# Top-2 gate chain of a Mamba and mixture-of-experts kernel: twelve VectorE links through PSUM, the rest on ScalarE and GpSimd

### What is the reference?

```python
xn = _layernorm(x)
# mamba branch
h = xn @ fc1_w.T + fc1_b
xc, z = jnp.split(h @ in_proj_w.T, 2, axis=-1)
u = silu(causal_conv4(xc, conv_w) + conv_b)
dt_low, Bm, Cm = jnp.split(u @ x_proj_w.T, [dt_rank, dt_rank + d_state], axis=-1)
dt = softplus(dt_low @ dt_proj_w.T + dt_proj_b)
# per time step: hstate = exp(dt * A) * hstate + (dt * u) * B;  y = sum_n hstate * C
y = (ys + u * D) * silu(z)
mamba = (y @ out_proj_w.T) @ fc2_w.T + fc2_b
# expert branch
gates = softmax(xn @ Wg + bg, axis=-1)
topk_gates, topk_idx = jax.lax.top_k(gates, 2)
topk_gates = topk_gates / jnp.sum(topk_gates, axis=1, keepdims=True)
moe = sum over the two of (xn @ We[e] + be[e]) * topk_gates
out = x + mamba + moe
```

### What does the change do?

The gate chain on VectorE goes from nineteen links to twelve, and its intermediate tiles move from SBUF into the PSUM bank that already holds the transposed logits (job LOGIT_TURN). The bias of the gate is added by ScalarE when it copies the logits, before the transpose. The links stand at other places: Q_LINK counts half steps, an even number is ahead of the scan of step q = number/2 and an odd one behind it, so that the first eleven lie at steps 32 to 37 and the reciprocal at step 47. ScalarE makes e2 = exp(l2 - l1) with four activations of one column each and 1 + e2 with a fifth, at step 43. GpSimd makes the last three products and sums at steps 50 to 52. The bank of the logits is now given back after the eleventh link (GATE_BANK), where before the first link released it. The wait of ScalarE's decays for the step sizes is also cut: at the first steps of each half they wait for their own quarter of dt, where before the first decay of the chunk waited for all four.

```diff
--- before.py
+++ after.py
@@ -57,9 +57,9 @@
 Q_EDGE = (17, 18, 19, 20, 21)
 Q_EDGE_ADD = 25
 Q_SILU = 29
-Q_TOP2 = tuple(range(32, 45))
-Q_E2 = 48
-Q_SHARE = (50, 51, 52, 53, 54, 55)
+Q_LINK = (65, 66, 67, 68, 69, 70, 71, 72, 73, 74, 75, 94)
+Q_GATE_POOL = 30 + 20
+Q_E2 = 30 + 13
 Q_STATS = (24, 25, 26, 27)
 Q_AGGR = 31
 Q_NORM = 32
@@ -177,7 +177,7 @@
         b_out_at = sb("b_out_at", [P, DM])
         b_out = b_out_at[G0:G0 + NE + 1, :]
         w_gate = sb("w_gate", [P, 2, KT, NE], F32R)
-        b_gate = sb("b_gate", [P, TB, NE])
+        b_gate = sb("b_gate", [P, 1])
         prio = sb("prio", [P, 1, NE])
         cw = sb("cw", [P, DT, TAPS])
         cb = sb("cb", [P, DT])
@@ -254,6 +254,7 @@
         ln_chain = sem("ln_chain")
         norm_chain = sem("norm_chain")
         gate_chain = sem("gate_chain")
+        gates_set = sem("gates_set")
         e2_ready = sem("e2_ready")
         front_filled = sem("front_filled")
         side_filled = sem("side_filled")
@@ -297,7 +298,7 @@
         out_ready = sem("out_ready")
 
 
-        N_LOADS = 18 + KT + TB
+        N_LOADS = 18 + KT + 1
         N_MEMSETS = 6 + NE
         N_CONSTS = N_MEMSETS + 2
 
@@ -376,7 +377,8 @@
         N_CONV = DT * HIST
         N_EDGE = len(Q_EDGE) + 1
         N_NORM = 4 + TB
-        N_GATE = len(Q_TOP2) + len(Q_SHARE)
+        N_GATE, N_TOP2, GATE_BANK = 12, 7, 11
+        N_GT = 1
 
 
         def moe_added_at(ck, i, j):
@@ -399,7 +401,7 @@
             kind, k = job
             return {
                 XNT: (xnL_ready, f.count(KT, k + 1)), XC: (conv_chain, f.count(N_CONV, HIST * (k + 1))),
-                LOGIT: (logit_ready, f.count(1, 1)), LOGIT_TURN: (gate_chain, f.count(N_GATE, 1)), XDBL: (xdL_ready, f.count(1, 1)),
+                LOGIT: (logit_ready, f.count(1, 1)), LOGIT_TURN: (gate_chain, f.count(N_GATE, GATE_BANK)), XDBL: (xdL_ready, f.count(1, 1)),
                 BC: (bc_ready, f.count(1, 1)), DELTA: (dt_ready, f.count(DT, k + 1)),
                 DUT: (duT_ready, f.count(2, k + 1)),
             }[kind]
@@ -506,8 +508,7 @@
             ]
             for k in range(KT):
                 loads.append((s_exp[k].rearrange("p (e o) -> p e o", o=DM), We[:, k * P:(k + 1) * P, :].rearrange("e p o -> p e o")))
-            for t in range(TB):
-                loads.append((b_gate[:, t, :], bg.rearrange("(a n) -> a n", a=1).to_broadcast((P, NE))))
+            loads.append((b_gate[0:NE, :], bg.rearrange("(n a) -> n a", a=1)))
             assert len(loads) == N_LOADS
 
             def load_x(g):
@@ -694,6 +695,22 @@
                 apart(pool, passed)
                 pool.tensor_scalar(xb[:, XB_SLOT[m], t, :], duT[:, t, half * HD:(half + 1) * HD], bc[:, ck.part, t, n:n + 1],
                                    1.0, ALU.mult, ALU.mult).then_inc(xb_pool, 1)
+
+            def join_gates(f, link):
+
+                k1, k2 = (gw[:, i, :, :] for i in range(2))
+                e2, share = (gs[:, i, :].unsqueeze(2).to_broadcast([P, TB, NE]) for i in (4, 6))
+                if link == 0:
+                    pool.wait_ge(gate_chain, f.count(N_GATE, N_GATE))
+                    pool.tensor_tensor(k2, k2, e2, ALU.mult).then_inc(gates_set, 1)
+                elif link == 1:
+                    pool.wait_ge(gates_set, f.count(3, 1))
+                    pool.tensor_tensor(k1, k1, k2, ALU.add).then_inc(gates_set, 1)
+                else:
+
+                    wait(pool, gT_ready, f.count(N_GT, -N_GT))
+                    pool.wait_ge(gates_set, f.count(3, 2))
+                    pool.tensor_tensor(gates[:, f.part, :, 0:NE], k1, share, ALU.mult).then_inc(gates_set, 1)
 
             def save_state(ck, pair):
 
@@ -724,6 +741,8 @@
                     if has_front:
                         if q in Q_EDGE:
                             edge_part(f, Q_EDGE.index(q))
+                        if Q_GATE_POOL <= q < Q_GATE_POOL + 3:
+                            join_gates(f, q - Q_GATE_POOL)
                         if q == Q_EDGE_ADD:
                             edge_add(f)
                         for k in range(DT):
@@ -777,13 +796,17 @@
                                        scale=cw[:, k, HIST:HIST + 1], bias=ub[:, 0, k:k + 1]).then_inc(xc_ready, 1)
                 if q == Q_LOGIT[-1] + 3:
                     bank = take(f, (LOGIT, 0))
-                    act.copy(logitT[:], bank[0:NE, :]).then_inc(logit_ready, 1)
+                    act.activation(logitT, bank[0:NE, :], ACT.Identity, bias=b_gate[0:NE, :]).then_inc(logit_ready, 1)
                 if q == Q_SILU:
                     act.wait_ge(edge_chain, f.count(N_EDGE, N_EDGE))
                     act.activation(u[:, f.part, :, :], u[:, f.part, :, :], ACT.Silu).then_inc(u_ready, 1)
                 if q == Q_E2:
-                    act.wait_ge(gate_chain, f.count(N_GATE, len(Q_TOP2)))
-                    act.activation(gs[:, 4, :], gs[:, 3, :], ACT.Exp).then_inc(e2_ready, 1)
+                    act.wait_ge(gate_chain, f.count(N_GATE, N_TOP2))
+                    for t in range(TB):
+                        act.activation(gs[:, 4, t:t + 1], gs[:, 0, t:t + 1], ACT.Exp, bias=gs[:, 2, t:t + 1],
+                                       scale=-1.0).then_inc(e2_ready, 1)
+                    act.wait_ge(e2_ready, f.count(TB + 1, TB))
+                    act.activation(gs[:, 5, :], gs[:, 4, :], ACT.Identity, bias=gates[:, 0, 0, NE:NE + 1]).then_inc(e2_ready, 1)
                 if q == Q_XD[-1] + 3:
                     bank = take(f, (XDBL, 0))
                     wait(act, c_stored, f.count(16))
@@ -850,8 +873,8 @@
 
                 m, kk = q // HK, q % HK
                 k, n = m // NSTATE * HK + kk, m % NSTATE
-                if q == 0:
-                    act.wait_ge(dt_ready, ck.count(DT, DT))
+                if m % NSTATE == 0:
+                    act.wait_ge(dt_ready, ck.count(DT, k + 1))
 
                 wait(act, scan_done, ck.count(STEPS, q - DT + 1))
                 act.activation(dA[:, q % DT, :], dt[:, ck.part, k, :], ACT.Exp, scale=A[:, k, n:n + 1]).then_inc(dA_ready, 1)
@@ -915,51 +938,47 @@
                     for t in range(TB):
                         dve.bn_aggr(mv[:, t, :], stat[:, t, :]).then_inc(ln_chain, 1)
 
-            def top2(f, q):
-
-
-                if q not in Q_TOP2 + Q_SHARE:
-                    return
-                n = (Q_TOP2 + Q_SHARE).index(q)
-
-                def wide_of(col):
-                    return gs[:, col, :].unsqueeze(2).to_broadcast([P, TB, NE])
-
-                lg, eq, r, k1, l2, k2 = (gw[:, i, :, :] for i in range(6))
-                if n == 0:
+            def top2(f, link):
+
+
+                bank = bank_of((LOGIT_TURN, 0))
+                lg, eq, r, l2 = (bank[:, i * TB * NE:(i + 1) * TB * NE].rearrange("p (t e) -> p t e", t=TB) for i in range(4))
+                k1, k2 = (gw[:, i, :, :] for i in range(2))
+                best, first, second, total, share = (gs[:, i, :] for i in (0, 1, 2, 5, 6))
+                order = prio[:].to_broadcast([P, TB, NE])
+
+                def each(col):
+                    return col.unsqueeze(2).to_broadcast([P, TB, NE])
+
+                if link == 0:
                     dve.wait_ge(front_filled, front_count(f, (LOGIT_TURN, 0)))
-                    wait(dve, e2_ready, f.count(1))
-                wait(dve, gate_chain, f.count(N_GATE, n))
-                if n == len(Q_TOP2):
-                    dve.wait_ge(e2_ready, f.count(1, 1))
-                if n == N_GATE - 1:
-
-                    wait(dve, gT_ready, f.count(1, -1))
-                logits = bank_of((LOGIT_TURN, 0))[:, 0:TB * NE].rearrange("p (t e) -> p t e", t=TB)
-                links = (
-                    lambda: dve.tensor_tensor(lg, logits, b_gate[:], ALU.add),
-                    lambda: dve.tensor_reduce(gs[:, 0, :], lg, AX_X, ALU.max),
-                    lambda: dve.tensor_tensor(eq, lg, wide_of(0), ALU.is_equal),
-                    lambda: dve.tensor_tensor(r, eq, prio[:].to_broadcast([P, TB, NE]), ALU.mult),
-                    lambda: dve.tensor_reduce(gs[:, 1, :], r, AX_X, ALU.max),
-                    lambda: dve.tensor_tensor(k1, r, wide_of(1), ALU.is_equal),
-                    lambda: dve.scalar_tensor_tensor(l2, k1, -BIG, lg, ALU.mult, ALU.add),
-                    lambda: dve.tensor_reduce(gs[:, 2, :], l2, AX_X, ALU.max),
-                    lambda: dve.tensor_tensor(eq, l2, wide_of(2), ALU.is_equal),
-                    lambda: dve.tensor_tensor(r, eq, prio[:].to_broadcast([P, TB, NE]), ALU.mult),
-                    lambda: dve.tensor_reduce(gs[:, 1, :], r, AX_X, ALU.max),
-                    lambda: dve.tensor_tensor(k2, r, wide_of(1), ALU.is_equal),
-                    lambda: dve.tensor_tensor(gs[:, 3, :], gs[:, 2, :], gs[:, 0, :], ALU.subtract),
-
-                    lambda: dve.tensor_scalar(gs[:, 5, :], gs[:, 4, :], 1.0, None, ALU.add),
-                    lambda: dve.reciprocal(gs[:, 6, :], gs[:, 5, :]),
```

(45 more changed lines are left out.)

### What did one profiled run look like?

The page is one execution under the profiler, slowest core; times in us unless marked ns, Lnnn a source line. Parts: engine busy times, 40 slices in busy tenths (PEclk is TensorE's granted clock), DMA queues, the critical chain, the costliest instruction groups (busy, mean ns, idle before and its releaser), DMA issues.

```text
span 4030.0 us, 92878 instructions
## 1 busy us (share of the span) xinstructions
PE 3707.4 (92%) x24616; PEld 3072.4 (76%) x24616; DVE 3691.7 (92%) x4936; ACT 3305.2 (82%) x6297; POOL 3657.7 (91%) x4442
## 2 busy tenths in 40 slices
PE   4899999999999999999999999999999999999998
PEld 2777777777777777777777777777777777777777
DVE  2999999999999999999999999999999999999996
ACT  2988888888888887888878888888888888888885
POOL 1899999999999999999999999998999999999997
PEclk8999999999999999999999999999999999999999
DMA  2222222222222222223222222222222222222222
GB/s 68 74 80 84 86 86 80 87 78 86 84 82 87 79 84 83 87 79 88 80 83 85 83 85 81 81 86 84 80 88 79 86 84 85 82 83 81 80 83 66
DMA packets 210661, 331.03 MB, mean 82 GB/s; under 512 B 25449, under 2 KB 78194, under 8 KB 210082
## 3 DMA queue, kind: packets, MB, share of 16 engines
q1 hardware_dynamic: 210082, 324.37, 26.2%
HBM read 306.46 MB, written 17.83 MB: 80 GB/s over the span
## 4 chain that ended last, share of the span: by engine, by line
PE 58%; issue 15%; POOL 11%; DVE 10%; ACT 3%; DVEq 1%; POOLq 0%; SPq 0%; DMA 0%; ACTq 0%
PE ps_j L1108 26%; PE ps_x L1226 16%; PE ps_a L1237 13%; POOL prod L681 6%; DVE h L1050 5%; POOL xb L695 2%; PE ps_j L1197 2%; DVE u L978 1%; POOL wide L666 1%; DVE xnT L996 1%; DVE acc L1038 1%; POOL dt L659 1%; ACT dA L857 1%; ACT xb L834 1%; POOL state L704 1%
## 5 line engine op out<-in xcount | busy, mean ns | idle before, releaser
L681 POOL TENSOR_TENSOR prod<-h,c_wide 128x512 f32<-128x512 f32 x2048 | 2638.6, 1293 | 249.6 <-DVE h L1050 164.0
L1050 DVE TENSOR_TENSOR_SCAN h<-dA,state,ps_x 128x512 f32<-128x512 f32 x2048 | 2586.5, 1270 | 232.8 <-PE ps_x L1226 148.7
L857 ACT ACTIVATE dA<-dt,A 128x512 f32<-128x512 f32 x2048 | 1468.0, 717 | 146.8 <-DVE h L1050 126.3
L834 ACT ACTIVATE xb<-duT,bc 128x256 f32<-128x256 f32 x3072 | 1431.5, 499 | 110.6 <-PE ps_x L1226 108.9
L1226 PE MATMUL ps_x<-ident,xb 128*128 128x128 f32 x8192 | 1255.8, 276 | 161.8 <-DVE h L1050 72.9
L1226 PEld LDWEIGHTS ps_x<-ident,xb 128*128 128x128 f32 x8192 | 975.8, 141 | 549.1 <-issue 194.5
L1237 PE MATMUL ps_a<-ident,prod 128*128 128x128 f32 x8192 | 1210.2, 273 | 25.3 <-ACT yT L847 24.6
L1237 PEld LDWEIGHTS ps_a<-ident,prod 128*128 128x128 f32 x8192 | 954.8, 141 | 32.0 <-issue 31.2
L1108 PE MATMUL ps_j<-w_exp,xnT 128*128 128x512 f32 x3072 | 924.1, 417 | 0.8 <-ACT duT L820 0.8
L1108 PEld LDWEIGHTS ps_j<-w_exp,xnT 128*128 128x128 f32 x3072 | 520.6, 190 | 67.6 <-ACT duT L820 1.1
L1108 PE MATMUL ps_j<-xnT,w_xz 128*128 128x512 f32 x1536 | 482.8, 423 | 22.7 <-DVE xnT L996 20.3
(11 more groups left out here) (125 smaller groups left out, 2533.0 us busy)
## 6 DMA issues: line engine op xcount, KB each, us to landing
c_wide<-c_rows SPq DMA_DIRECT2D x1024, 256.0 KB, 3.1
xin<-in_L_attn_x_dram SPq DMA_DIRECT2D x32, 512.0 KB, 4.8
acc<-in_L_attn_x_dram SPq DMA_DIRECT2D x32, 512.0 KB, 4.2
out_dram<-acc SPq DMA_DIRECT2D x128, 128.0 KB, 1.7
h<-in_L_attn_in_proj_w_dram SPq DMA_DIRECT2D x1, 1024.0 KB
dt<-in_L_ffn_We_dram SPq DMA_DIRECT2D x1, 1024.0 KB
u<-in_L_ffn_We_dram SPq DMA_DIRECT2D x1, 1024.0 KB
c_rows<-small SPq DMA_DIRECT2D x32, 32.0 KB, 2.6
```

Of the source, the lines that this page charges most:

```text
L681: pool.tensor_tensor(prod[:, PROD_SLOT[i], :], h[:, m % H_SLOTS, kk, :], c_wide[:, C_SLOT[m], :], ALU.mult).then_inc(prod_ready, 1)
L834: act.activation(xb[:, XB_SLOT[m], t, :], duT[:, t, half * HD:(half + 1) * HD], ACT.Identity, scale=bc[:, ck.part, t, n:n + 1]).then_inc(x ...
L857: act.activation(dA[:, q % DT, :], dt[:, ck.part, k, :], ACT.Exp, scale=A[:, k, n:n + 1]).then_inc(dA_ready, 1)
L1050: dve.tensor_tensor_scan(h[:, m % H_SLOTS, kk, :], dA[:, q % DT, :], ps_x[X_SLOT[q]][:], state[:, slot_before(ck), n, k:k + 1], ALU.mult, ...
```

### What were the times without the change?

| | before |
|---|---|
| time, median of 3 runs | 4034.13 us |
| profiled execution, its own time | 4031.79 us |
| span of the profiled execution | 4030.0 us |
| granted TensorE clock, mean | 0.992 |
| busy: TensorE (matmul) | 3707.4 us, 92% |
| busy: VectorE | 3691.7 us, 92% |
| busy: GpSimd | 3657.7 us, 91% |
| busy: ScalarE | 3305.2 us, 82% |
| the scan (L1050), 2048 of them | 2586.5 us, 1270 ns each |
| GpSimd's product with C (L681), 2048 of them | 2638.6 us, 1293 ns each |
| nineteen VectorE groups of the gate chain (L940 to L959), summed | 268 us, 8.4 us per chunk |
| idle time of VectorE before the scan | 232.8 us, 148.7 of it ended by TensorE's ps_x |
| idle time of GpSimd before its product | 249.6 us, 164.0 of it ended by the scan |

### Faster or slower?

Slower: a run takes 1.8% more time than it did.

The changed kernel took 4103.47 us (4098.72 to 4105.19, 4 runs) against 4031.78 us of the kernel before on the same chip (the three runs of the table of before and a fourth): a ratio of 1.0176, 95% interval 1.0158 to 1.0194. It is slower by about 72 us, or 2.2 us per chunk.

What follows compares the result with a forecast made beforehand. It took VectorE, GpSimd and TensorE as all nearly full over the 62 us gate chain. About 1.1 us given back less 0.7 us of GpSimd work made net 0.4 us per chunk, some 13 us: 4020 us, range 3980 to 4048.

Steps and rivals of the forecast that it cites:

- What VectorE would save: Gate chain on VectorE: twelve links at 0.16 us instead of 8.4 us per chunk, about 6.4 us per chunk, 206 us over 32 chunks.
- a VectorE that no longer lags: The 62 us of the gate chain: GpSimd's idle time and TensorE's waits for scans give back about 1.1 us per chunk.
- The weaker wait of the decays: First decays of a chunk on ScalarE: the weaker wait buys nothing visible.
- ScalarE's five activations: ScalarE, busy for 22.78 of 32 us: the prediction counted four small added activations, 0.8 us.
- the three GpSimd products: GpSimd's fullest stretch: three products of about 0.24 us each add 0.7 us per chunk, 23 us in all.
- holding the bank of the logits until the eleventh link: B transpose at step 38 waits for the eleventh link at step 37: under 0.3 us, counted inside the range.
- The strongest other way: GpSimd sets the pace, VectorE's freed time turns idle: plus 0.5 us net per chunk, 4050 us; chance of slower 0.24.

### Why was the prediction wrong?

**The outcome.** The changed kernel took 4103.47 us instead of 4031.78 because three side effects of the rewrite each lengthened the path, while the 148 us of VectorE work that it saved shortened it by 7 us at the most: a longer stop of VectorE at the head of the hardware loop (with the head moved by sixteen empty instructions the span fell by 36.8 us, from 4096.9 to 4060.1), a bank that TensorE had to wait for (22.4 us of span, when the waiting job was put one step later), and three small products on a full GpSimd (23.5 us, when they were put back on VectorE). With all three undone the kernel took 4016.89 us against 4026.42 of before. By the medians of the runs, each against the kernel before of its own series, the three are worth 36.8, 24.5 and 19.9 us.

**What VectorE would save: right.** The prediction said about 6.4 us per chunk, 206 us in all, from links of 1.0 us that would become 0.16 us. The links did fall to 0.165 to 0.20 us; the first product with prio, a small table of tie-break ranks, from 1041 to 176 ns. By the sum of the groups the chain went from 268 to 69 us, a saving of 199. The busy time of the engine fell by 148 us only, as in the records an instruction overlaps its neighbours by about 0.1 us and a sum of means counts that twice. The Trainium skill, in "SBUF — State Buffer", section "SBUF: two separate sides", states that VectorE with two SBUF inputs and GpSimd share a port pair that one of them holds for its whole instruction; the trace agrees, since the same product took 1041 ns with both inputs in SBUF, beside GpSimd products of 1.29 us, and 176 ns with one in PSUM.

**That a VectorE that no longer lags would give back 1.1 us per chunk: wrong, and this step gave the prediction its sign.** With the three products added to the kernel before, steps 48 to 59 took 23.86 and 23.61 us in the first and second chunk of a turn. With the same products in the changed kernel, its head moved and its bank free, they took 23.86 and 24.00, though VectorE was busy for only 20.64 us there instead of 22.68. With the products back on VectorE as well they took 23.21 and 23.19 us against 23.22 and 23.08 before: nothing for the freed time. Steps 32 to 47 came to 28.85 us in both chunks against 28.87 and 29.12. The 100% busy VectorE of steps 48 to 63 was not what set their length; GpSimd, busy for 29.26 of 29.60 us, was. The prediction counted some two us per chunk in which GpSimd idles as a wait for a lagging VectorE. The waits of GpSimd that the profile of before lists in steps 32 to 59 make 0.95 us per chunk, and they end with TensorE's transposes of the C products (ps_a), as here:

```profile
2012.64 1.28 POOL L681 TENSOR_TENSOR prod<-h,c_wide 128x512 f32<-128x512 f32 x1 [0.99 <-PE ps_a L1237]
```

With all three costs undone they are 0.97 us. The waits of TensorE's weight loads for scans, which the prediction counted too, did not fall either: 173.7 us in all before, 200.5 with everything undone. And the chain that ended last before the change had only 10% of VectorE in it. Of the 9.5 us that the kernel with everything undone is faster, 6 come from its loop head: the time from scan to scan over the branch is 3.58 us instead of 4.04, 13 times. In the profiled executions steps 4 to 31 and 32 to 47 took 2.7 and 4.1 us less in all over the 28 chunks of the mean, and that is the most that the freed time can have brought. Left open is a shift inside steps 32 to 37, which in the changed kernel became 0.47 us longer in the first chunk of a turn and 0.29 us shorter in the second. With the products back on VectorE 0.12 us of the first were left (10.56 us against 10.44). The weaker wait of the decays and ScalarE's five activations were not tried by themselves; in the kernel with everything undone they are in place and cost nothing that shows.

**That the three GpSimd products cost 0.7 us per chunk: right.** Alone in the kernel before they added 20.1 us, 0.63 us per chunk. Taken back out of the changed kernel they were worth 23.5 us of span. The prediction had them in the sum, but set against a gain that wasn't there.

**That holding the bank of the logits until the eleventh link costs under 0.3 us per chunk: wrong in size.** The hold alone, put into the kernel before, made TensorE wait 14.1 us in all and the time rise by 15.7 us, 0.5 us per chunk. In the changed kernel with its loop head moved, the free bank took 1.35 us off steps 38 and 39 in the first chunk of a turn and 0.18 in the second. At full clock the first figure is 0.86 us; the rest is four stretches at half the clock. The reason is the order in which TensorE takes its work: the B transposes stand ahead of other jobs of step 38 in one program, so everything behind them is late too. The trace of before showed the wait beforehand. The B transposes started at 2007.33 us and the VectorE instruction at the place of the new eleventh link, 2007.49 us, ended 0.16 us later: 0.32 us of wait at the least.

**The loop head: missed.** The prediction didn't mention it, and it is the largest of the three. After a branch back VectorE stood still for 4.20 us instead of 2.61. The head of the loop had moved to another place in VectorE's stream of instructions, as the rewrite had taken instructions out ahead of the loop too. That the body isn't at fault is shown by the kernel with sixteen empty instructions ahead of the loop, in which the same body pauses for 3.62 us from scan to scan instead of 5.90. That the stops are fetches of instructions is the likely reading of the records: transfers of 8192 bytes of instructions land 1.4 to 1.6 and 3.9 to 4.2 us after each branch of the changed kernel, 1.3 to 1.7 us before VectorE goes on, but the records do not say for which engine. The Trainium skill, in "Runtime: NRT & Kernel Launch", section "Instruction fetch mechanics", states that a taken branch can force a fetch of its target before the engine goes on, and that instructions are fetched in fixed blocks. The trace agrees with both as far as it goes: before, one stop of about 3.3 us behind each branch; in the changed kernel one of 2.9 us, and a second of 2.3 us three recorded instructions later.

**The clock: missed too.** Some pauses of TensorE cost more than their own length. Granted was 0.50 (1.2 GHz) in stretches of 3.4 us, five behind pauses of 2.2 to 2.8 us at the branch back and six behind the wait of 1.0 us for the bank, and the steps in them took 1.0 to 1.7 us longer. With the head moved the five were gone, 6 us, which is why that brought 36.8 us and not the 30 us of the pauses alone. The last four at the bank, 6.6 us, went when it was free.

**The strongest other way.** It was put at 4050 us, from the GpSimd products and the bank hold without any gain. Its own terms, 0.7 and 0.2 us, make 0.9 us per chunk and so 29 us, 4063 us; the 0.5 us that it was given do not follow from them. Those two, undone in the changed kernel, were worth 46 us. That path to a slower kernel was the right one and a slower kernel had only 0.24; what it lacked was the loop head, the true size of the hold and the clock.

### What carries over to other kernels?

Where two engines are at 99 to 100%, one of them can set the pace alone, and freeing the other then gives nothing, as here. Before such a change, look for the waits that the freed engine ends, and do not pay for it with work on the other full one. When scratch moves into a shared buffer, price the hold by when the next user comes in its own program order, and by all that stands behind it. In a kernel with a hardware loop, compare the pause at the branch back before and after any change of code on an engine of the path: here sixteen empty instructions ahead of the loop were worth 37 us, more than half of what the change had cost.

### What did the runs show of the hardware?

- The pause of an engine at a loop's branch depends on what stands ahead of the loop: VectorE's mean scan-to-scan time over the branch was 5.90 us in the changed kernel, and 3.62 with the same body behind sixteen empty instructions. In the kernel before it was 4.04.
- Most steps of this program repeat to about 0.01 us from chunk to chunk, and nearly all to 0.03, as long as the granted clock stays at 1.00. So a difference of 0.2 us in one step can be placed from one trace each.
- Pauses of 1.0 to 2.8 us of a nearly full TensorE were followed in some turns, not in all, by 3.4 us at half the clock; which turns could not be told from the traces.
